# The attention product ahead of the o projection, its denominators in the banks of the sums

**Trace summary.** The page is one execution under the profiler, slowest core; times in us unless marked ns, Lnnn a source line. Parts: engine busy times, 40 slices in busy tenths (PEclk is TensorE's granted clock), DMA queues, the critical chain, the costliest instruction groups (busy, mean ns, idle before and its releaser), DMA issues.

```text
span 988.9 us, 18366 instructions
## 1 busy us (share of the span) xinstructions
PE 958.9 (97%) x6917; PEld 563.8 (57%) x6917; DVE 660.0 (67%) x1429; ACT 425.2 (43%) x838; POOL 100.9 (10%) x124
## 2 busy tenths in 40 slices
PE   7999889989999999999999999999999999999997
PEld 5777636465655656565564646464646464646544
DVE  5897877867668585766848484858585858575333
ACT  5777354353445344444433343434343433334232
POOL 1010110202020020201002020202020202010000
PEclk9999989999999999999999999999999999999999
DMA  7112011021210302121010203030202121111010
GB/s 243 44 64 75 12 65 42 3 86 22 87 22 10 96 0 85 21 64 22 24 51 14 77 8 84 9 77 13 72 23 62 34 51 42 22 42 22 1 22 21
DMA packets 16724, 45.29 MB, mean 46 GB/s; under 512 B 3504, under 2 KB 6320, under 8 KB 16688
## 3 DMA queue, kind: packets, MB, share of 16 engines
q1 hardware_dynamic: 14528, 36.95, 11.0%
q0 software_dynamic: 2160, 7.87, 5.0%
HBM read 28.56 MB, written 16.25 MB: 45 GB/s over the span
## 4 chain that ended last, share of the span: by engine, by line
PE 83%; DVE 11%; issue 3%; ACT 2%; DMA 0%; DVEq 0%; ACTq 0%
PE ffp L354 44%; PE wp L354 18%; PE yp L354 13%; PE yp L424 3%; DVE att L1062 3%; DVE att L1057 2%; PE wp L444 1%; DVE ln_stats L945 1%; DVE xt_lo L990 1%; PE acc L393 1%; DVE h_lo L940 1%; PE wp L370 1%; DVE att L1067 1%; PE wp L424 1%; ACT h_hi L750 0%
## 5 line engine op out<-in xcount | busy, mean ns | idle before, releaser
L354 PE MATMUL ffp<-h_hi,w 128*128 128x512 f16 x1024 | 388.8, 380 | 4.5 <-DVE h_lo L940 4.5
L354 PE MATMUL ffp<-h_lo,w 128*128 128x512 f16 x1024 | 388.1, 379 | 0.0
L940 DVE SCALAR_TENSOR_TENSOR h_lo<-ffp,h_hi 128x512 f16<-128x512 f32 x192 | 130.4, 682 | 212.2 <-ACT h_hi L750 212.2
L750 ACT ACTIVATE h_hi<-ffp 128x512 f16<-128x512 f32 x192 | 113.9, 593 | 274.0 <-PE ffp L354 273.9
L354 PEld LDWEIGHTS ffp<-h_hi,w 128*128 128x128 f16 x1024 | 100.0, 98 | 141.1 <-DVE h_lo L940 23.0
L354 PEld LDWEIGHTS ffp<-h_lo,w 128*128 128x128 f16 x1024 | 100.3, 98 | 111.0
L354 PE MATMUL yp<-w,h_hi 128*128 128x256 f16 x496 | 111.7, 275 | 4.5 <-DVE att L1067 4.5
L354 PE MATMUL yp<-w,h_lo 128*128 128x256 f16 x496 | 111.5, 274 | 0.0
L1062 DVE RECIPROCAL att<-att 128x512 f32<-128x512 f32 x32 | 107.2, 3351 | 0.5
L1391 POOL DMA_DIRECT2D out<-fo x15 | 13.4, 893 | 583.6 <-ACT fo L756 583.6
L734 ACT ACTIVATE v_f<-kv,pos_cols 128x264 f32<-128x264 f32 x128 | 56.7, 509 | 16.6 <-DVE kv L997 16.0
(11 more groups left out here) (182 smaller groups left out, 1438.7 us busy)
## 6 DMA issues: line engine op xcount, KB each, us to landing
xa<-x SPq DMA_DIRECT2D x16, 512.0 KB, 3.3
pos_rows<-pos_rows_in SPq DMA_DIRECT2D x16, 512.0 KB, 4.5
x1n<-x SPq DMA_DIRECT2D x16, 512.0 KB, 3.3
out<-x1n SPq DMA_DIRECT2D x15, 512.0 KB, 5.1
out<-fo POOLq DMA_DIRECT2D x15, 512.0 KB, 5.2
h_hi<-k SPq DMA_DIRECT2D x2, 512.0 KB, 6.3
qsc<-wkv_t SPq DMA_DIRECT2D x1, 512.0 KB, 5.8
h_lo<-k SPq DMA_DIRECT2D x1, 512.0 KB, 4.8
```

Source lines behind the costliest of these rows:

```text
L354: return nc.tensor.matmul(dst, lhs, rhs, start=start, stop=stop)
L750: nc.scalar.activation(dst, hidden_bank(n)[:], ACT.Relu).then_inc(s_hh, 1)
L940: return nc.vector.scalar_tensor_tensor(out=dst, in0=src, scalar=scalar, in1=hi, op0=sign_op, op1=ALU.subtract)
```

**Old kernel.**

- median of three executions: 991.25 us
- profiled execution: time, span: 990.57 us, 988.9 us
- TensorE matmul (PE) busy: 958.9 us, 97%
- VectorE (DVE) busy: 660.0 us, 67%
- ScalarE (ACT) busy: 425.2 us, 43%
- GpSimd (POOL) busy: 100.9 us, 10%
- mean granted TensorE clock: 0.993 of full speed
- chain that ended last: PE 83%, DVE 11%, issue 3%, ACT 2%
- PE idle before L354 ffp<-h_hi (the second layer): 4.5 us, ended by DVE h_lo L940

**Task.**

```python
def cosformer(x):                       # B, L, E = 2, 4096, 256; 16 heads of 16
    q = relu(x @ Wq.T + bq); k = relu(x @ Wk.T + bk); v = x @ Wv.T + bv
    q_, k_ = concat([q * sin, q * cos]), concat([k * sin, k * cos])   # per head
    kv = einsum('nld,nlm->ndm', k_, v)
    z = 1 / maximum(einsum('nld,nd->nl', q_, k_.sum(axis=1)), 1e-4)
    return (einsum('nld,ndm->nlm', q_, kv) * z) @ Wo.T + bo

def ffn(x):                             # weights are +1 or -1; 512x1024, 1024x1024, 1024x256
    h = relu(s0 * (concat([x, -x]) @ k0)) * 2
    h = relu(s1 * (h @ k1)) * 2
    return s2 * (h @ k2)

x = x + layernorm(cosformer(layernorm(x)))
x = x + layernorm(ffn(layernorm(x)))
```

**Patch.** In the second half TensorE's order becomes block 0, block 1, attention product, o projection, block 2, in place of block 0, o projection, block 1, attention product, block 2. The denominators go to the acc banks. On VectorE and ScalarE the second block's split comes ahead of the o bias and its standard deviation, and on VectorE the denominators stand ahead of the o bias. The waits on the o bias and the denominators are moved with them.

```diff
--- before.py
+++ after.py
@@ -656,27 +656,29 @@
 
                 c = f + 1
                 layer1(f, 0)
-                project_o(c)
                 def free():
                     pe.wait_ge(s_fo, f * T + T)
-                    if attention:
-                        pe.wait_ge(s_ob, c * KE + KE)
-                        scaled(c + 1)
-
-                layer1(f, 1, free)
+                    scaled(c + 1)
+
                 if attention:
-                    attend(c + 1)
+                    layer1(f, 1, free)
+                    attend(c + 1, acc)
+                    project_o(c)
+                else:
+                    project_o(c)
+                    layer1(f, 1)
                 layer1(f, 2)
                 layer1(f, 3)
                 layer1(f, 4)
                 layer1(f, 5)
-                if attention:
-                    pe.wait_ge(s_den, c * G + 2 * G)
+                pe.wait_ge(s_ob, c * KE + KE)
                 transpose_x2(c)
                 layer1(f, 6)
                 layer1(f, 7)
                 if attention:
                     pe.wait_ge(s_att, c * KE + 2 * KE)
+                else:
+                    pe.wait_ge(s_fo, f * T + T)
                 for t in range(T):
                     layer2(f, t)
                 layer0(f + 1)
@@ -894,8 +896,8 @@
             def ff_at(f, attention):
                 c = f + 1
                 hidden(f, 8)
+                hidden(f, 9)
                 std(ln_o, c)
-                hidden(f, 9)
                 norm(ln_o, c, ob, ob, s_on)
                 hidden(f, 10)
                 if attention:
@@ -1313,11 +1315,12 @@
             def ff_at(f, attention, pos_q):
                 c = f + 1
                 hidden(f, 8)
+                hidden(f, 9)
+                if attention:
+                    denominators(c + 1, acc)
                 bias_o(c)
                 scale_shift(ln_o, c)
-                hidden(f, 9)
                 if attention:
-                    denominators(c + 1)
                     invert(c + 1, 0)
                 hidden(f, 10)
                 if attention:
```

**Estimate beforehand.** The prediction took VectorE's run up to the h_lo splits to hold up a nearly always busy TensorE. 8 x 1.5 = 12 us, less about 0.5 us, gave 1002.7 us, range 999 to 1005.5.

**Outcome.** The kernel now needs 1.8% more time.

The kernel after takes 1008.9 us, the median of four executions (1007.48 to 1009.36), against 991.21 us for the kernel before (989.81 to 991.31): a ratio of 1.0176, 95% interval 1.0163 to 1.0188. It is slower by 17.7 us. The forecast was 1002.7 us with a range of 999 to 1005.5: the direction was right, the size was too small.

What follows compares the result with a forecast made beforehand.

Steps and rivals of the forecast that it cites:

- the reciprocal and the split behind it come 1.5 us late: VectorE, attention iterations: o bias between denominators and reciprocal moves the split from 726.80 to 728.3; TensorE waits 1.5 us.
- hangs on the same run of VectorE and shifts by the same 1.5 us: The next split, which releases TensorE's block 5, comes 1.5 us later too, so nothing is caught up there.
- eight iterations "that have attention": Second half: the change acts on eight iterations of about 48.7 us, each 1.5 us longer, 12 us together.
- 0.5 us for fp32 products that stand side by side: TensorE: adjacent fp32 products may save a tenth or two per iteration, about 0.5 us taken off the sum.
- VectorE has slack again: VectorE, behind the split that releases block 5: slack was claimed there, with no size given.
- The strongest way to the other side: VectorE's run proves shorter, earlier denominators remove each iteration's 0.6 us stall: 5 us gained, 986.5 us; chance of faster 0.06.

Runs made afterwards that it cites:

- sine product first: Kernel after, with GpSimd multiplying the sine part of the next queries ahead of the residual addition in the second half; 1004.39 us, ratio 1.0143.
- short clamps: Kernel after, with each of the four denominator clamps per second-half iteration covering 32 of its 512 columns; 999.16 us, ratio 1.0082.

**Why the direction was right and the size wrong.**

The forecast was 1002.7 us, slower by 11.5 us; measured were 1008.9 us, slower by 17.7 us. Blocks 0 to 7 are the eight that TensorE makes of the second dense layer in each iteration; it may start block n + 2 once VectorE has split block n.

The main cause is that, in the iterations with attention, the o bias with its layer norm statistics now stands inside a stretch of VectorE that has almost no pause. Before the change it ran in 4.39 us of VectorE's otherwise idle time (712.84 to 717.23), while TensorE finished the o projection and multiplied block 1 of the second layer; the attention product, beside which the forecast saw it too, started only at 717.64. After it, the o projection comes behind the attention product, and the o bias (4.34 us) stands between the denominators and the first reciprocal. The denominators start 2.88 us earlier, which gives back part: TensorE's block 4 starts 1.39 us late, which over the eight iterations is 11.2 of the 17.7 us. Two runs show it. With the o bias and its moments covering 32 of the 256 columns of each row (the rest of the tile keeps old values), which took 2.47 us in place of 4.34, and TensorE in its new order, the iteration fell by the same 1.87 us, from 50.59 to 48.72 us, and the kernel took 993.73 us in place of 1008.9. With TensorE in its old order, the denominators in their new banks, and the new order on VectorE and ScalarE, block 4 came 4.27 us late and the kernel took 1039.3 us.

Point by point:

- The forecast said that the reciprocal and the split behind it come 1.5 us late and make TensorE wait for block 4. Measured: 1.40 us at the split, and 1.39 us at block 4. Right.
- It said that the next split "hangs on the same run of VectorE and shifts by the same 1.5 us". **This step failed.** It comes 1.92 us late in seven of the eight iterations. A 128x4 operation of VectorE between the two splits, part of the next layer norm, takes 0.69 us in place of 0.17, since it now meets GpSimd's multiplication for the next queries and ends with it (740.07 and 740.04 us). In the eighth iteration GpSimd has no multiplication, and the loss is 1.37 us. With the multiplication put ahead of GpSimd's residual addition no instance was long, each of the seven iterations was 0.54 us shorter, and the kernel took 1004.4 us in place of 1008.9. The Trainium skill's page "SBUF — State Buffer", section "Who interferes with whom", states that a VectorE instruction with two SBUF inputs contends with a GpSimd instruction that reads SBUF, and that one with at most one SBUF input, outside the two-port modes, does not. The trace agrees: the long operation has two such inputs, and the statistics ahead of it, with one, keep their 1.39 us beside the same multiplications.
- It counted eight iterations "that have attention". **The ninth, without it, was left out**, though the diff changes its order on VectorE and ScalarE. There the o bias now waits for the split of block 1, starts at 929.98 in place of 907.55 us (10.53 and 4.46 us behind the output norm that opens the iteration), and its norm on ScalarE stands ahead of block 2's high half; TensorE then waits 2.08 us for block 4. It costs 2.39 us. With the old order put back in that iteration alone it took 45.49 us again.
- It took off 0.5 us for fp32 products that stand side by side, a term that no row stood behind. No such gain shows: block 2, which follows all of them, starts 11.56 us behind the output norm that opens the iteration, 11.47 us before the change.
- It said that behind the second split "VectorE has slack again". There was little. With two of the four clamps of the denominators moved behind that split, the stall of 1.3 us ahead of block 4 went away, one of 1.15 us came ahead of block 6, and the kernel took 1010.0 us. The slack had been 0.3 us: in the kernel after, the split of block 4 ended at 746.26 us and block 6 started at 746.54.
- The strongest way to the other side, that the earlier denominators would take the stalls away, did not come. Even with the short o bias a wait of 0.56 us stayed ahead of block 5 in seven of the eight iterations; only the eighth, without GpSimd's multiplication, lost it and took 48.13 us, 48.64 before.

The sum as it should have been: 7 x 1.92 + 1.37 + 2.39 = 17.2 us, where 11.5 us was forecast. The three parts are the o bias in the run (1.40 x 8 = 11.2 us), the stretched operation (0.52 x 7 = 3.6 us) and the iteration without attention (2.4 us). The measured difference is 17.7 us. The rest lies within what executions of one kernel differ by (1.5 us before, 1.9 us after). In the two profiled ones the stage ahead of these iterations also ends 1.5 us later after the change (515.33 and 513.79 us). No edit of any run touches that stage, and it ends between 512.9 and 515.3 us in the ten traces; TensorE's granted clock falls there at other places (120 to 135 and 200 to 205 us before, 135 to 145 and 195 to 210 us after).

**What to carry to other kernels.**

When an order is changed, add up the whole stretch in which the engine that others wait for has no pause (here VectorE), from its first released operation to the last one that the busiest engine (here TensorE) waits for, and ask of each operation whether its input still comes in time to run in a gap ahead of that stretch. Work moved about inside such a stretch only moves the stall; only work taken out, or started in idle time, shortens it. List every loop and every peeled or conditional iteration that the diff touches, and lay the third engine's timeline beside the shifted one, since two instructions that never met may now meet.

**What the runs showed of the hardware.**

A VectorE operation of 0.17 us with two inputs in SBUF took 0.69 us beside a GpSimd multiplication and ended 0.03 us behind it. A reciprocal (3.35 us), a split that reads a PSUM bank (0.63 us) and the statistics (1.39 us) beside GpSimd's work kept their lengths.

TensorE's clock can make a stall cost more than its length. With the new order on VectorE and ScalarE and the old one on TensorE, the granted clock behind a wait of 4.13 us was 0.50 (1.2 GHz) for twelve matmuls, with starts 0.43 us apart in place of 0.22, and block 5 started 1.1 us later than by the wait alone (5.98 in place of 4.86 us). With the o bias ahead of the denominators again it fell behind five of eight waits of 2.94 us. In the iteration without attention a wait of 2.06 to 2.08 us left it at 1.00 in the kernel after (the iteration took 47.88 us), with the sine product first and with the short o bias, while it fell in three other runs (half of the denominators put off, short clamps, o bias ahead), where that iteration took 49.41 us. The stalls of 1.3 us in the kernel after left it at 1.00. The Trainium skill's page "TensorE: Matmul & The Clock Gate", section "What's actually happening", names the same two levels and ties them to how busy the array has been. The traces agree.
